# Splitting a pair's maxima before the last value block is staged, and the first value product in two halves

## What was changed

GpSimd splits the maxima of pair 2g+2 before it stages the fourth value block of group g, not after it. In `step`, the value product of the first quarter is made in two halves of 256 queries, as those of the other three quarters are: the first half between the second and third score tile, the second behind the fourth. The first half alone carries the start flag for the bank.

```diff
-            def stage_values(g, first=False):
-                for kc in range(NT):
-                    if not first:
+            def stage_values(g, kcs=range(NT)):
+                for kc in kcs:
+                    if g:
                         pool.wait_ge(S["pv_done"], 4 * g - 3 + kc)
                     pool.tensor_copy(Vst[:, kc, :, 0:DH + 1], Vaug[:, g, kc, :, :]).then_inc(S["v_staged"], 1)
...
             for g in range(1, G):
-                stage_values(g)
+                stage_values(g, range(NT - 1))
                 if g < G - 1:
                     split_max(2 * g + 2)
+                stage_values(g, (NT - 1,))
+                if g < G - 1:
                     split_max(2 * g + 3)
...
                 for j in range(GH):
                     mm = pe.matmul(OT_BANK[VW * j:VW * (j + 1), at:end], Vst[:, c, j, :], probs[:, c % 2, j, at:end],
-                                   start=c == 0, stop=c == NT - 1, tile_position=(0, VW * j), skip_group_check=True)
+                                   start=c == 0 and half != 1, stop=c == NT - 1, tile_position=(0, VW * j), skip_group_check=True)
...
                     tile(g, c, 1)
-                    if back % NT:
-                        values(back // NT, back % NT, 0)
+                    values(back // NT, back % NT, 0)
                     tile(g, c, 2)
                     if n < 8 * G:
                         scores_for_max(n + 1)
                     tile(g, c, 3)
-                    values(back // NT, back % NT, 1 if back % NT else None)
+                    values(back // NT, back % NT, 1)
```

More of the change, by code:

```diff
@@ L440, in _ @@
             pool.wait_ge(S["v_evac"], 1)
-            stage_values(0, first=True)
+            stage_values(0)
             split_second(1)
```

## What the kernel has to compute

```python
def _attention(x, W_q, W_k, W_v, W_o):
    b, l, dm = x.shape
    d_head = dm // N_HEADS
    scale = sqrt(N_HEADS / dm)
    def split(y):
        return y.reshape(b, l, N_HEADS, d_head).transpose(0, 2, 1, 3)
    q = split(x @ W_q.T)
    k = split(x @ W_k.T)
    v = split(x @ W_v.T)
    attn = jax.nn.softmax(scale * jnp.einsum('bnqd,bnkd->bnqk', q, k), axis=-1)
    o = jnp.einsum('bnqk,bnkd->bnqd', attn, v)
    o = o.transpose(0, 2, 1, 3).reshape(b, l, dm)
    return o @ W_o.T
```

## The kernel as it stood

| what | value |
|---|---|
| time, median of 3 runs | 203.96 us (203.7 to 205.87) |
| profiled execution: its own time | 204.0 us |
| profiled execution: span | 202.2 us |
| TensorE matmul (PE) busy | 177.0 us, 88% |
| VectorE (DVE) busy | 148.1 us, 73% |
| ScalarE (ACT) busy | 134.0 us, 66% |
| GpSimd (POOL) busy | 56.6 us, 28% |
| granted TensorE clock, mean | 0.984 |
| 61.5 to 124.5 us (five groups), TensorE busy | 11.6 to 11.9 of each 12.5 to 12.8 us |
| the chain of waits, by line | L760 values 12%, L730 scores for exp 11%, L718 scores for max 5%, L1478 row maxima 5%, L745 transpose of maxima 1%, L421 staging 1% |

### One profiled run, no edit

One profiled execution on the slowest core, in us unless ns is written; L12 is line 12 of the kernel. 1 busy time (PEld: TensorE's weight loads), 2 busy tenths in 40 slices (PEclk: granted clock), 3 DMA queues, 4 the chain that ended last, 5 costly groups with the idle time before them and its releaser, 6 DMA issues.

```text
span 202.2 us, 3779 instructions
## 1 busy us (share of the span) xinstructions
PE 177.0 (88%) x1269; PEld 88.8 (44%) x1269; DVE 148.1 (73%) x273; ACT 134.0 (66%) x299; POOL 56.6 (28%) x153
## 2 busy tenths in 40 slices
PE   0589979699999998989989898999999999999950
PEld 0257656244343333433433333363536664844530
DVE  2767465997668998787887899649946733399995
ACT  2011575979779676877877788768564465779891
POOL 8996100086210101111013111105500213001663
PEclk9999999999999999999999999999999999999985
DMA  4999615995996000000000000000000000000002
GB/s 145 350 393 333 162 60 160 293 223 157 294 244 146 0 3 5 1 1 6 2 2 4 1 2 6 2 6 0 0 3 2 0 0 0 0 0 3 0 2 105
DMA packets 7821, 15.74 MB, mean 78 GB/s; under 512 B 1210, under 2 KB 3194, under 8 KB 7546
## 3 DMA queue, kind: packets, MB, share of 16 engines
q1 hardware_dynamic: 7546, 15.37, 25.5%
q0 software_dynamic: 256, 0.13, 0.3%
HBM read 10.68 MB, written 4.72 MB: 76 GB/s over the span
## 4 chain that ended last, share of the span: by engine, by line
PE 62%; DVE 14%; issue 11%; ACT 5%; DMA 4%; POOL 2%; SPq 1%; DVEq 0%; POOLq 0%; ACTq 0%
PE bank L760 12%; PE bank L730 11%; PE bank L988 7%; PE bank L841 6%; PE bank L718 5%; DVE maxes L1478 5%; DMA hyper<-in_L_cond_Wdd 4%; PE bank L541 3%; PE bank L962 3%; PE bank L741 2%; PE bank L812 2%; PE bank L643 1%; ACT spare L1110 1%; PE bank L745 1%; POOL Vst L421 1%
## 5 line engine op out<-in xcount | busy, mean ns | idle before, releaser
L1478 DVE TENSOR_REDUCE maxes<-bank 128x2 f32<-128x1024 f32 x64 | 76.6, 1223 | 15.0 <-PE bank L718 14.9
L1255 ACT ACTIVATE probs<-bank 128x512 f32<-128x512 f32 x128 | 68.1, 601 | 12.7 <-PE bank L730 9.8
L730 PE MATMUL bank<-Qst,Kst 64*128 64x512 f32 x128 | 43.7, 462 | 0.5 <-ACT probs L1255 0.5
L718 PE MATMUL bank<-Kst,Qst 64*128 64x512 f32 x128 | 38.2, 447 | 2.5 <-DVE maxes L1478 2.5
L760 PE MATMUL bank<-probs,Vst 128*32 128x256 f32 (+1 forms) x400 | 37.9, 451 | 0.0
L730 PEld LDWEIGHTS bank<-Qst,Kst 64*128 64x128 f32 x128 | 18.8, 184 | 24.9 <-ACT probs L1255 14.7
L718 PEld LDWEIGHTS bank<-Kst,Qst 64*128 64x128 f32 x128 | 16.0, 184 | 8.8 <-DVE maxes L1478 7.6
L421 POOL COPY Vst<-spare 128x36 f32<-128x36 f32 x32 | 6.6, 219 | 42.5 <-PE bank L760 42.5
L413 POOL CAST max_split<-maxes 128x8 fp32r<-128x8 f32 x16 | 3.0, 189 | 50.5 <-DVE maxes L1478 50.5
L988 PE MATMUL bank<-up_T,hT 128*128 128x512 f32 x32 | 14.9, 599 | 0.0
L841 PE MATMUL bank<-hT,gate_hiddenT 128*128 128x512 f32 x32 | 14.9, 599 | 0.0
(11 more groups left out here) (202 smaller groups left out, 270.2 us busy)
## 6 DMA issues: line engine op xcount, KB each, us to landing
hyper<-in_L_cond_Wdd SPq DMA_DIRECT2D x4, 512.0 KB, 6.0
hyper<-in_L_cond_Wdu SPq DMA_DIRECT2D x4, 512.0 KB, 8.5
kept_rows<-Qst SPq DMA_DIRECT2D x8, 256.0 KB, 3.8
kept_rows<-hyper SPq DMA_DIRECT2D x8, 256.0 KB, 3.2
Qst<-kept_rows SPq DMA_DIRECT2D x2, 512.0 KB, 7.6
Kst<-kept_rows SPq DMA_DIRECT2D x2, 512.0 KB, 8.8
Qst<-kept_rows SPq DMA_DIRECT2D x2, 320.0 KB, 5.2
Kst<-kept_rows SPq DMA_DIRECT2D x2, 320.0 KB, 6.0
```

The lines of the kernel that those rows point to most:

```text
L718: mm = pe.matmul(S_BUF[n % 2][:, i * L:(i + 1) * L], Qst[at:at + SEP, pair, t * P:(t + 1) * P], Kst[at:at + SEP, pair, :], start=True, sto ...
L730: pe.matmul(ring_bank(key), Kst[at:at + SEP, pair, c * P:(c + 1) * P], Qst[at:at + SEP, pair, :], start=True, stop=True).then_inc(S["ring_ ...
L1255: act.activation(probs[:, c % 2, j, :], ring_bank(("e", g, c, j)), ACT.Exp, scale=ATTN_SCALE).then_inc(S["ring_done"], 1)
L1478: dve.tensor_reduce(maxes[:, pair % 2, :, t], S_BUF[n % 2][:, :].rearrange("p (q k) -> p q k", k=L), AX_X, ALU.max).then_inc(S["s_maxed"], 1)
```

## Measured

Run time went down by 1.1%.

The changed kernel takes 202.04 us in the median (201.41 to 202.45), the kernel before 204.06 us beside it: a ratio of 0.9893, 95% interval 0.9861 to 0.9925. It is faster by 2.0 us. The profiled execution took 201.86 us with a span of 200.1 us, 2.1 us less than before.

A forecast was written before the change was run, and what follows sets the result against it. TensorE was taken to bound the attention stage. Five times 0.87 less 0.4 us is 2.4 us; with 0.1 us for the rest, 204.0 less 2.5 gives 201.5 us, range 199.8 to 203.3 us.

The forecast's parts named there:

- 4.4 us gained: At the transpose of a pair's maxima: five TensorE waits for GpSimd's split go, about 0.87 us each in groups 2 to 6.
- 2.0 us lost: At the early first half of the first quarter's value product: a new wait for VectorE's evacuation, 0.4 us per group.
- 0.1 us for all the rest: Whole kernel: 0.1 us added to the 2.4 us gain for everything besides the removed and new waits.
- TensorE sets the pace of the attention groups: Attention stage: TensorE bounds it, so removing its five waits, 4.4 us in all, shortens the path.
- groups follow each other every 12.5 to 12.8 us: Attention stage: the spacing of successive groups, read from the profile before the change.
- the maxima were long ready: GpSimd's order: maxima ready at 99.88 us, split held behind staging; moved ahead, its 0.4 us fits in GpSimd's idle time.
- the first half would meet VectorE's copy: First quarter's value product: TensorE reaches the half near 103.1 us, the bank's evacuation ends at 103.53 us; 0.4 us wait per group.
- the halves by themselves gain or lose perhaps 0.1 us a group: First quarter's value product: same cost in halves, perhaps 0.1 us a group either way by how evenly ScalarE is fed.
- In the last group nothing was gained: Last group, with no row maxima in the way of the evacuation: next to nothing expected from the change.
- The strongest way to the slower side: VectorE's evacuation one row maximum (1.23 us) later: six groups lose 7.4 us against 4.4 gained, 207 us; slower overall 0.08.

## Looking back

### Why the forecast of 201.5 us came out, and what was mis-sized in it

The main cause of the measured 2.0 us: GpSimd's new order took away five waits of TensorE for the split maxima, 4.4 us in all, and the early first half of the value product put five new ones in their place, 2.9 us in all, for VectorE's copy of the bank that the half writes. Shown by parts: with the new order alone the kernel took 199.33 us, with the halves alone 203.53 us, with both 202.04 us, against 204.06 to 204.2 us before. So the second part of the change costs 2.7 us beside the first.

The remaining 0.5 us can be told too, from the length of the five attention groups, 61.54 us before. The new order alone made them 4.7 us shorter. The halves alone, which meet no wait of their own, made them 0.7 us shorter. With both they are 2.06 us shorter, so the new waits cost 3.3 us. Both kinds of wait cost a little more than the idle time that the trace gives: where nothing holds TensorE, the transpose starts 0.57 us after the value product ahead of it, though that product's record lasts 0.64 us, and a wait takes this overlap as well. From start to start, the old wait cost 0.93 us for 0.87 us of idle time (1.50 us against 0.57), and the new one 0.63 us for 0.56 (0.96 us from the score tile ahead to the half, against 0.33 with the halves alone). Measured so, the five new waits are 0.74 us once and 0.63 to 0.64 us four times, 3.3 us in all.

That the forecast came within 0.6 us is therefore luck in part. It had 4.4 us gained, 2.0 us lost and 0.1 us for all the rest, where 4.7, 3.3 and 0.7 us were measured: a loss sized 1.3 us too small was made up for by gains sized 0.9 us too small.

- That TensorE sets the pace of the attention groups, and that taking its wait away moves the end by as much: right. With the order alone the five groups went from 61.54 us to 56.86 us, 4.7 us where the waits had been 4.4 us of idle time, and no other engine refilled the gap. That groups follow each other every 12.5 to 12.8 us was misread, though the sum doesn't use it: from one waiting transpose to the next it is 11.3 to 13.0 us in the kernel before. TensorE's busy share says little here: 88% before, 88% with the change, 89% with the new order alone. The Trainium skill, "Trainium Kernel Development and Optimization", Performance Expectations, calls matmul busy time a bad measure of how close a kernel is to its roofline, since matmuls are pipelined. These traces agree as far as they go, as the share moved by one point while the time fell by 2.4% with the new order alone. What told the limit was the row of waits and who ended them.
- That the maxima were long ready and the split only stood behind the wrong work in GpSimd's order: right. In the kernel before the split began at 102.50 us, right behind the staging; now it ends at 99.62 us, 1.8 us ahead of the transpose, and the transpose follows the value product directly.
- That the first half would meet VectorE's copy: right, and its size was the step that missed. The forecast had 0.4 us per group, 2.0 us in all; measured were 0.67 us once and 0.56 to 0.57 us four times, 2.9 us of idle time. TensorE came to the half 0.87 us behind the end of the last value product and the copy ended 1.28 us behind it (101.45, 102.32 and 102.73 us), just as laid out, a difference of 0.41 us. What was left out is the hand-over, the time from the end on one engine to the start on the other: the half began 0.15 us after the copy's end. The old wait of 0.87 us came with its hand-overs in it, read off the trace; the new one was built from two ends and had none. For a sum of this kind, a wait is the gap between two ends plus the hand-over, and the latter is read from another pair of rows. The Trainium skill, "Perfetto Trace Analysis", Per-engine timelines (DVE / Act Engine Instruction), has the semaphore update spread to the other engines only after the end that the profiler reports; the 0.15 us behind the copy agrees with that.
- That the halves by themselves gain or lose perhaps 0.1 us a group: right in size, but the sum had 0.1 us for all the rest. With the halves alone each of the five groups was 0.13 to 0.15 us shorter, 0.7 us in all, which the time of the whole kernel barely shows (a ratio of 0.9979, 0.9956 to 1.0001). With the new order, and both halves placed late, behind the fourth score tile, the kernel took 199.27 us against 199.33 us with the product whole; so it is the early place that earns, not that there are two halves. Why it earns is open: that ScalarE is fed more evenly, as the forecast had it, isn't shown. In the last group nothing was gained, as forecast: from the last copy inside the groups to the last group's own it is 10.92 us before and after.
- The strongest way to the slower side, that the copy comes one row maximum later, didn't happen: the copy kept its distance of 1.28 us from the end of the last value product. Forced by moving the copy in VectorE's order, it made 210.3 to 214.4 us, over the 207 us named for it. The waits then were 2.0 us, 10.0 us in all, in five groups where the forecast had counted six; in the two groups in which TensorE's granted clock stayed at 1.00 they cost 1.43 and 1.45 us for 1.44 us of added wait, and in others the clock fell as well.

Not tried: moving the copy ahead of the second row maximum, so that the early half finds the bank free. Whether that would only shift the wait to the row maxima is open.

### What to carry to other kernels

Before work is moved earlier on the engine that sets the pace, look up what it waits for at its new place: here a half product moved ahead of two score tiles ran into the copy of the bank that it writes, and gave back over half of what the other part of the change had won. A change of two parts is to be costed, and tried, part by part, since a part that is harmless behind an old wait (203.53 us alone, against 204.2) can cost 2.7 us once that wait is gone. A change of order on an engine with time to spare can be worth a lot: 0.4 us of GpSimd's work, done one step sooner, was worth 4.9 us by itself.

### What the runs showed of the hardware that wasn't expected

With the bank's copy moved behind the third row maximum, TensorE stood still 2.00 us in each of five groups and was busy between. One execution of this kernel was traced, of 214.35 us. After three of these waits its granted clock was found at 0.50, the lower of its two levels (1.2 of 2.4 GHz), and the value product of a half took 1.04 to 1.08 us instead of 0.64 us; after the other two it stayed at 1.00 and the half took 0.64 us. So in this execution equal waits had unequal prices: 1.4 us of added wait cost its own length in two groups and up to 4.2 us in another. In the changed kernel, with waits of 0.56 to 0.67 us, and in the kernel before, with 0.87 us, the clock was 1.00 in all of these groups.
